# Two graph-attention layers: the six operations of the feature split, one in each of slots 2 to 7

**Profiler page.** The page is one execution under the profiler, slowest core; times in us unless marked ns, Lnnn a source line. Parts: engine busy times, 40 slices in busy tenths (PEclk is TensorE's granted clock), DMA queues, the critical chain, the costliest instruction groups (busy, mean ns, idle before and its releaser), DMA issues.

```text
span 2910.9 us, 143649 instructions
## 1 busy us (share of the span) xinstructions
PE 2525.0 (87%) x68140; PEld 2436.8 (84%) x68140; DVE 2331.9 (80%) x3350; ACT 2193.9 (75%) x1411; POOL 56.6 (2%) x92
## 2 busy tenths in 40 slices
PE   4699889978999889998799888998889988898985
PEld 3599889978899789988799878998789988897985
DVE  2578878877888788886898977888778877897886
ACT  1568768767887588875888768887589867996895
POOL 0000000000000000000000000000000000000000
PEclk9799999999999999999999999999899999999997
DMA  5833232003510054101440024300251000110110
GB/s 123 105 39 55 39 54 47 18 17 56 117 40 32 3 99 88 40 18 25 111 61 33 18 46 97 54 32 18 46 111 40 18 18 33 61 47 3 47 47 31
DMA packets 47420, 144.61 MB, mean 50 GB/s; under 512 B 4208, under 2 KB 5872, under 8 KB 38640
## 3 DMA queue, kind: packets, MB, share of 16 engines
q0 software_dynamic: 17408, 33.56, 12.9%
q1 hardware_dynamic: 29424, 101.86, 10.0%
HBM read 218.76 MB, written 17.30 MB: 81 GB/s over the span
## 4 chain that ended last, share of the span: by engine, by line
PE 43%; DVE 27%; ACT 17%; issue 10%; DMA 2%; SPq 0%; DVEq 0%; POOL 0%; ACTq 0%; POOLq 0%
PE bank L361 35%; ACT L L468 13%; DVE G L722 8%; DVE L L714 5%; PE bank L334 5%; DVE st L678 3%; ACT X L437 2%; DVE V L613 1%; PE bank L326 1%; DVE X L705 1%; PE bank L347 1%; DMA stage<-in_adj_dram 1%; DVE FE L607 1%; DVE X L673 1%; DVE F L573 1%
## 5 line engine op out<-in xcount | busy, mean ns | idle before, releaser
L468 ACT ACTIVATE L<-sB,sd 128x2048 int8<-128x2048 f32 x1024 | 1980.1, 1995 | 237.0 <-PE bank L361 198.3
L361 PE MATMUL bank<-V,G 128*128 128x65 f16 x32768 | 1143.3, 195 | 132.9 <-DVE G L722 86.3
L361 PEld LDWEIGHTS bank<-V,G 128*128 128x128 fp8e4 x32768 | 1089.6, 99 | 142.6 <-DVE G L722 91.1
L361 PE MATMUL bank<-V,L 128*128 128x65 f16 x32768 | 1142.9, 195 | 73.9 <-DVE tt L640 37.9
L361 PEld LDWEIGHTS bank<-V,L 128*128 128x128 fp8e4 x32768 | 1102.7, 99 | 97.6 <-issue 82.5
L714 DVE SCALAR_TENSOR_TENSOR L<-L,M 128x1024 int32<-128x1024 int32 x512 | 625.1, 1221 | 356.2 <-ACT L L468 354.8
L722 DVE SCALAR_TENSOR_TENSOR G<-M,L 128x1024 int32<-128x1024 int32 x512 | 624.0, 1219 | 0.0
L334 PE MATMUL bank<-Wx,XT 128*128 128x264 f32 x1024 | 276.7, 408 | 41.2 <-DVE sd L575 27.7
L404 ACT ACTIVATE XT<-bank 128x512 f32<-128x512 f32 x128 | 74.7, 595 | 280.6 <-PE bank L326 280.6
L334 PEld LDWEIGHTS bank<-Wx,XT 128*128 128x128 f32 x1024 | 185.2, 196 | 76.9 <-DVE sd L575 34.7
L607 DVE TENSOR_TENSOR FE<-F,E 128x1040 f32<-128x1040 f32 x128 | 158.4, 1238 | 6.1 <-ACT E L416 3.9
(11 more groups left out here) (65 smaller groups left out, 615.6 us busy)
## 6 DMA issues: line engine op xcount, KB each, us to landing
sB<-s_rows SPq DMA_DIRECT2D x64, 1024.0 KB, 5.0
stage<-in_adj_dram POOLq DMA_DIRECT2D x64, 512.0 KB, 8.7
X<-in_x_dram SPq DMA_DIRECT2D x8, 2048.0 KB, 11.0
out_dram<-X SPq DMA_DIRECT2D x8, 2048.0 KB, 12.2
s_rows<-sT SPq DMA_DIRECT2D x16, 32.0 KB, 2.6
X<-in_L_gnn_W_dram SPq DMA_DIRECT2D x2, 128.0 KB, 2.2
Wx<-in_L_gnn_W_dram SPq DMA_DIRECT2D x2, 128.0 KB, 2.2
bx<-in_L_gnn_b_dram SPq DMA_DIRECT2D x1, 128.0 KB, 3.2
```

The source lines that it names most:

```text
L361: last = pe.matmul(o, weights(buf, slot, i, r), V[:, n % 2, t, 2 * q + part, :], start=t == 0 and i % PER_BANK == 0 and part == 0, stop=t ...
L468: last = act.activation(L8[:, slot % RING, :].bitcast(I8).rearrange("p (i r) -> p i r", r=2)[:, :, r], sB[:, n % 2, :], ACT.Sign, bias=sd[ ...
```

**Starting point.**

- time, median of 3 runs (lowest, highest): 2913.46 us (2909.22 to 2925.19)
- profiled execution: its time, its span: 2912.82 us, 2910.9 us
- TensorE matmul, weight load: 2525.0 us (87%), 2436.8 us (84%)
- VectorE: 2331.9 us (80%)
- ScalarE: 2193.9 us (75%)
- mean granted TensorE clock: 0.956
- chain of waits by engine: PE 43%, DVE 27%, ACT 17%, issue 10%, DMA 2%

**Reference program.**

```python
def layer(x, adj, W, b, a_src, a_dst):          # b only in layer 0
    f = (x @ W + b).reshape(B, N, H, C)
    logits = leaky_relu(s_src[:, :, None, :] + s_dst[:, None, :, :], 0.2)
    logits = where(adj[..., None] == 1, logits, NEG)
    out = einsum('bijh,bjhc->bihc', softmax(logits, axis=2), f)
...
x = _layernorm(x + layer0(x, adj))
x = _layernorm(x + elu(layer1(x, adj)))
```

**Patch.** In unit n the split of unit n + 1 is put, one operation to a slot, in slots 2 to 7 instead of two to a slot in slots 5 to 7. Where the factors of a new pass are computed later than slot 2, the six operations are spread from that slot to slot 7; this is so for the first unit of a layer-1 pass, whose factors come in slot 5. For the first unit of a layer-0 pass they come in slot 2. In a slot the split stands behind the division, the addition and the ELU.

```diff
+    EXPONENTS = {}
     for s, (b, l) in enumerate(STREAM):
...
         put(DVE_JOBS, last + LAG_DVE + 2, "exponents", s)
+        EXPONENTS[s] = last + LAG_DVE + 2
...
         if n + 1 < UNITS:
+            st = SID[UNIT[n + 1][0:2]]
+            first = max(J * n + 2, EXPONENTS.get(st, 0))
             for i in range(6):
-                put(DVE_JOBS, J * n + 5 + i // 2, "V", n + 1, i)
+                put(DVE_JOBS, first + i * (J * n + 8 - first) // 6, "V", n + 1, i)
```

**Forecast.** It took the kernel as bound by TensorE's mask matmuls with VectorE close behind. Stalls giving back 40 to 58 us, less 15 us of new waits, net about 30 us, made 2883 us, range 2845 to 2925 us.

**Effect.** Faster: a run takes 1.2% less time than it did.

The changed kernel takes 2880.97 us (2875.34 to 2886.54, 4 runs) against 2911.68 us before (the three runs of the table above and a fourth): a ratio of 0.988, with a 95% interval of 0.9855 to 0.9906, or 30.7 us less. The profiled span went from 2910.9 to 2877.6 us, 33.3 us less.

A forecast was written before the change was run, and what follows sets the result against it.

The forecast's parts named there:

- its net (30 us): Whole kernel: 40 to 58 us given back, less 15 us charged for new waits, leaves about 30 us gained.
- VectorE has room in slots 2 to 4: Slots 2 to 4: whether the moved splits pay depends on VectorE's room; it sits idle 354.8 us for ScalarE's signs.
- The load itself: VectorE's six split operations in a unit: five or six microseconds, four of 1.24 us and two of 0.70.
- One stall for the G masks shortened or avoided in each pass gives 40 to 58 us: TensorE's G mask waits: one stall of about 3.6 us shortened or avoided in each of 16 passes, 40 to 58 us.
- 15 us of new waits in slots 3 and 4: Slots 3 and 4, also holding division and layer-0 addition, become fullest after the bank reads; new waits cost 15 us.
- The way to a slower kernel: Splits in slots 2 to 4 delay division and masks, 0.6 us in some 55 units, 33 us, to 2946 us.

**Why the prediction was right in its time and wrong in a step.**

The prediction was 2883 us in a range of 2845 to 2925; 2881 was measured. Its direction and its net (30 us) were met; the place where it expected the gain was not, so the closeness of the number is in good part luck.

**Main cause of the outcome.** Two split operations to a slot made VectorE late in slots 5 to 7, most of all where these also hold other long side jobs, and TensorE then waited at two points that are not masks: the reading of the sum banks at a unit's end, and the banks of the projected features, which the next pass's transposes need back. One operation to a slot took TensorE's wait for the bank reads from 37.9 to 21.8 us, and that of the transposes from 35.9 to 25.1. Spread in only 14 of the 64 units, the seven that hold a layer-0 pass's layer-norm statistics and the seven behind them, it made the kernel faster by 0.68% (interval 0.42 to 0.94%); spread in all the others, by 0.40% (0.22 to 0.59%); spread in all, by 1.2%. The two waits together explain 25.1 us of a profiled span shorter by 33.3; the rest is taken up below.

**"VectorE has room in slots 2 to 4": right.** Its idle time for ScalarE's signs behind these slots' side jobs fell from 205.4 to 102.5 us, while TensorE's G waits in slots 2 to 4 rose by only 6.0 us. TensorE's share of the chain of waits rose from 43% to 57%. The load itself was read slightly low: the six operations take 6.35 us in a unit, not five or six.

**"One stall for the G masks shortened or avoided in each pass gives 40 to 58 us": this step failed.** The total wait for G was 86.3 us before and 85.6 after, and in slots 5 to 7, the ones relieved, it fell by 6.8 us (57.6 to 50.8). The stall it was sized by, 2.32 us and a slow group of 64 matmuls behind it at the end of a layer-1 pass, came back as 2.31 us and 3.65 us: it lies in a unit that makes V for the first unit of a layer-1 pass, and the prediction itself had said that the splits of such passes' openings stay where they were. Nor was there one in each of the 16 passes: in the trace before, stalls of 1.9 us or more stand in slot 7 of seven units, and six of these are units that the change leaves alone. The 58 us is 16 times 3.6; for the 40 no row was given. In its place stood 16.1 us at the bank reads, 9.0 us at the feature additions' banks (10.8 less at the transposes, 1.6 more at the projections, 0.2 more in single waits elsewhere), and 8.5 us less of TensorE busy time for the same matmuls, together 33.6 of a span shorter by 33.3. Of the 8.5 us it is not shown how much is the change's doing (see the last section).

**"15 us of new waits in slots 3 and 4": the sign right, the size too large and the slot another.** G waits in slots 2 to 4 rose by 6.0 us (28.8 to 34.8). Most of it, 4.8 us, is in slot 2, and 3.3 of that in the seven units where the first operation stands behind the 5.3 us of normalisation; slot 3 shows no G wait before or after. With the 6.8 us less in slots 5 to 7 the two cancel, which is why the G total stood still.

**That the net came out at 30 us** was therefore luck, two errors that offset each other. A net of 30 with a cost of 15 means a gain of 45 us; the trace shows about 39 (33.3 net and the 6.0 of new G waits), and nearly all of it from terms that the sum did not hold. The cost of 15 us was 6.0.

**The way to a slower kernel** (splits in slots 2 to 4 delaying the masks, 33 us) did not occur with one operation a slot, but it is real: with two in each of slots 2, 3 and 4 the G waits there were 70.4 us and the kernel kept only 0.27% (0.14 to 0.40%) of gain, although slots 5 to 7 were empty of the split in all but eight units. So an earlier place alone does not pay; one operation to a slot does.

**The gain outside those 14 units** is located less sharply. Spreading the split in the other 50 alone made the kernel 12 us faster by the timed ratio. In the trace of the full change these 50 units are 9.7 us shorter and their bank-read waits 9.6 us, which fits. In the trace of the spread in these units alone the bank-read waits fell by 7.9 us (37.9 to 30.0), but TensorE's idle time as a whole rose by 1.5 us and its busy time fell by 13.3; why that execution's clock was higher (0.961 against 0.956) stays open.

**What to carry to other kernels.**

When one engine's side jobs share its queue with what another waits for, look at the fullest slot and not at the mean: the same six operations gave 1.2% one to a slot, and 0.3% two to a slot earlier. Before sizing a gain by a stall in the trace, check that the edit touches the very unit in which that stall lies. And list all waits for the late engine: the masks had the longest line of these (86.3 us), but the gain was in two shorter ones (37.9 and 35.9 us), for buffers that it gives back.

**What was not expected of the hardware.**

The clock after a stall. In one of the units behind the statistics the next pass's transposes had waited 2.19 us for a bank, until 1320.41. For that stretch of the kernel before, the profile by windows (us, PE busy with its count, granted clock, DMA share, GB/s) reads:

```profile
1316.00:1320.00 4.00, 2.23 (x12) 1.00 0.02 6
1321.00:1322.00 1.00, 1.00 (x33) 0.86 0.00 0
1322.00:1323.00 1.00, 1.00 (x23) 0.50 0.00 0
```

The clock is full through the stretch in which TensorE was busy 2.23 us of 4, and falls to half (1.2 of 2.4 GHz) more than a microsecond after work has resumed; the matmuls go from 33 to 23 in a microsecond. At the same place in the kernel after, without the stall, the transposes start at 1304.47, and the row (PE, PEld, DVE, ACT and POOL, then the clock) reads:

```profile
1306.00:1307.00 1.00, 1.00 (x38) 1.00 (x35) 0.16 (x1) 1.00 (x1) 0.00 (x0) 1.00 0.00 0
```

The Trainium skill's page "TensorE: Matmul & The Clock Gate", Part 1, says that the gate has two levels only, half and full; the rows agree, with 0.50 and 1.00, and 0.86 in the one stretch in which it changed. The clock is also where to look for the 8.5 us by which TensorE's busy time fell. Here is this unit from its first mask matmul to the next unit's, before and after, each with the sum over all seven such units:

```profile
1285.29:1350.69 65.40, 53.55 (x1104) 0.90 0.06 19
...
sum 449.79, PE 362.89; mean PE 51.84
```

```profile
1271.20:1334.44 63.24, 50.95 (x1106) 0.95 0.06 20
...
sum 434.57, PE 354.41; mean PE 50.63
```

For the same work TensorE is busy 8.5 us less at a higher clock, as much as in the whole program. That the removed stalls caused it is not shown: in the kernel with the split spread in all units but these seven and the seven ahead of them, the transposes' wait over the span stayed (36.9 us) and still the seven units kept TensorE busy 357.6 us, 5.3 less than before.
